# Last many-head stage of a two-layer decoder: order of scores, last turned group and output matmuls

## What was changed

In stage 4, for all halves but the last, the fourth group of a half is turned behind the scores of the next half and no longer in front of them; the output matmuls go behind `part0` or `part2` of that next half, and ScalarE's copy of their result goes behind its own `part0` or `part2`. The copy of the fourth group, which was ScalarE's, now is VectorE's, behind the first of the next half's maxima; ScalarE copies groups 1, 2, 5 and 6 where it copied 1, 3, 5 and 7. The exponentials of a fourth group wait until the fourth group of the half before has been turned.

```diff
-        ACT_TURNS = {1: (3, 7), 3: (3, 7), 4: (1, 3, 5, 7)}
+        ACT_TURNS = {1: (3, 7), 3: (3, 7), 4: (1, 2, 5, 6)}
...
+        def overtaken(U, j):
+
+            return stage(U) in (4,) and (U % PAIRS, j) != (PAIRS - 1, 1)
...  TensorE, half(U, j)
                     scores(U, j)
                 elif f == 0 and j == 0:
                     scores0(U)
-                if attends(Z):
+                if overtaken(Z, k):
+                    turn_probs(Z, 4 * k + 3)
+                elif attends(Z):
                     probs_times_values(Z, k)
...
                 dense(U, 2 * j)
                 (part0, part2)[j](U)
+                if overtaken(Z, k):
+                    probs_times_values(Z, k)
                 if f in ATT:
                     turn_probs(U, 4 * j)
...  TensorE, part1 (and the same with 1 and 7 in part3)
-                if attends(U):
+                if attends(U) and not overtaken(U, 0):
                     turn_probs(U, 3)
...  VectorE, half(U, j)
                 f = stage(U)
+                Z, k = earlier(U, j)
                 if f in ATT:
                     for n in range(4 * j, 4 * j + 4):
                         maxima(U, n)
+                        if n == 4 * j and overtaken(Z, k):
+                            copy_probs(Z, 4 * k + 3)
...  VectorE, part1 (and the same with 1 and 7 in part3)
-                if attends(U):
+                if attends(U) and not overtaken(U, 0):
                     copy_probs(U, 3)
...  ScalarE, exps(U, n)
                 act.wait_ge(mx_done, 8 * att(U) + n + 1)
+                if n % 4 == 3 and overtaken(*earlier(U, n // 4)):
+                    Z, k = earlier(U, n // 4)
+                    act.wait_ge(*full("pT", Z, 4 * k + 3))
...  ScalarE, half(U, j)
-                if attends(Z):
+                if attends(Z) and not overtaken(Z, k):
                     copy_out(oT[k][:], "O", Z, k)
                 if j == 1 and f in (3, 4):
                     part2(U)
...
                     (part0, part2)[j](U)
+                if overtaken(Z, k):
+                    copy_out(oT[k][:], "O", Z, k)
                 if f in ATT:
                     exps(U, 4 * j + 2)
                     copy_probs(U, 4 * j)
```

More of the change, by code:

```diff
@@ L828, in part3 @@
                     center(3)
-                if attends(U):
+                if attends(U) and not overtaken(U, 1):
                     turn_probs(U, 7)
```

## What the kernel has to compute

```python
qh = split_heads(_proj(q, ln_q_w, ln_q_b, w_q, b_q))
kh = split_heads(_proj(k, ln_k_w, ln_k_b, w_k, b_k))
vh = split_heads(_proj(v, ln_v_w, ln_v_b, w_v, b_v))
...
bq = _rotary(bq)
bk = _rotary(bk)
p = jnp.einsum('bhnqd,bhnkd->bhnqk', bq, bk) / jnp.sqrt(jnp.asarray(hd, bq.dtype))
p = jnp.where(mask, p, jnp.finfo(p.dtype).min)
a = jax.nn.softmax(p, axis=-1)
o = jnp.einsum('bhnqk,bhnkd->bhnqd', a, bv)
...
return _proj(o, ln_o_w, ln_o_b, w_o, b_o)
```

## Where the time went without the edit

| | |
|---|---|
| median of 3 runs | 805.96 us (805.84 to 806.11) |
| the profiled execution | 808.89 us, its span 807.1 us |
| TensorE matmul (PE) | 771.3 us, 96% of the span |
| VectorE (DVE) | 502.7 us, 62% |
| ScalarE (ACT) | 422.6 us, 52% |
| GpSimd (POOL) | 312.7 us, 39% |
| mean granted TensorE clock | 0.994 |
| the changed stage | from about 502 to 655 us of the span |

### Profiler output for the unedited kernel

How to read it: one execution, slowest core, us unless ns; L and a number is a source line. 1 busy time by engine, 2 the same in 40 slices (tenths; PEclk the granted TensorE clock), 3 DMA queues, 4 the chain that set the end, 5 groups by cost and what they waited for, 6 DMA issues and landing times.

```text
span 807.1 us, 16936 instructions
## 1 busy us (share of the span) xinstructions
PE 771.3 (96%) x6093; PEld 624.1 (77%) x6093; DVE 502.7 (62%) x1386; ACT 422.6 (52%) x1254; POOL 312.7 (39%) x441
## 2 busy tenths in 40 slices
PE   7999999999999999999999999999999989999998
PEld 6887777777788888877777777777777767878876
DVE  4675677677622343147667766677788886566655
ACT  2445677677532223337776766666655676423320
POOL 3232222222233222323222226566678744616550
PEclk9999999999999999999999999999999999999999
DMA  8902233422052236000000003000000001235538
GB/s 315 374 2 73 73 81 112 100 73 74 1 144 73 73 80 138 14 0 2 2 1 2 1 2 118 15 14 15 14 15 28 27 28 39 81 85 166 159 118 312
DMA packets 57569, 61.46 MB, mean 76 GB/s; under 512 B 21296, under 2 KB 48176, under 8 KB 56464
## 3 DMA queue, kind: packets, MB, share of 16 engines
q1 hardware_dynamic: 54080, 51.03, 21.2%
q0 software_dynamic: 3408, 9.34, 3.4%
HBM read 31.10 MB, written 29.27 MB: 75 GB/s over the span
## 4 chain that ended last, share of the span: by engine, by line
PE 65%; ACT 11%; DVE 7%; POOL 6%; issue 5%; DMA 2%; another core or an unknown queue 1%; SPq 1%; POOLq 0%; DVEq 0%
PE pj L368 11%; PE pj L361 8%; PE pj L454 8%; PE ov L530 7%; PE sc L517 7%; ACT pr L1461 6%; PE sc L443 6%; POOL routed_y L1721 5%; PE ov L465 4%; PE sc L438 3%; PE pj L355 3%; DVE mx L980 2%; PE ov L368 2%; ACT qT L1468 1%
## 5 line engine op out<-in xcount | busy, mean ns | idle before, releaser
L1461 ACT ACTIVATE pr<-sc,mx 128x128 f32<-128x128 f32 x768 | 214.6, 414 | 84.3 <-DVE mx L980 84.3
L980 DVE TENSOR_REDUCE mx<-sc 128x4 f32<-128x512 f32 x192 | 119.2, 683 | 41.1 <-PE sc L443 41.0
L454 PE MATMUL pj<-idn,pr 128*128 128x128 f32 x768 | 120.5, 281 | 15.2 <-ACT pr L1461 10.7
L454 PEld LDWEIGHTS pj<-idn,pr 128*128 128x128 f32 x768 | 88.1, 143 | 42.6 <-issue 20.0
L987 DVE COPY pT<-pj 128x512 f32<-128x512 f32 x128 | 87.3, 686 | 38.0 <-PE pj L454 37.4
L1647 POOL TENSOR_SCALAR ve<-mv 128x2 f32<-128x2 f32 x40 | 14.1, 351 | 191.0 <-DVE mv L926 190.0
L1479 ACT ACTIVATE hT<-sc,vecs 128x256 f32<-128x256 f32 x64 | 30.4, 474 | 90.6 <-PE sc L517 90.6
L517 PE MATMUL sc<-xnT,W 128*128 128x256 f32 x256 | 64.1, 380 | 0.0
L530 PE MATMUL ov<-W,hT 128*128 128x256 f32 x256 | 60.5, 381 | 0.0
L1663 POOL TENSOR_SCALAR kM<-kraw,vecs 128x256 f32<-128x256 f32 x64 | 34.8, 558 | 62.5 <-ACT kraw L1447 62.5
L443 PE MATMUL sc<-kM,qT 32*128 32x256 f32 x768 | 55.0, 400 | 0.2 <-ACT hT L1479 0.2
(11 more groups left out here) (225 smaller groups left out, 1522.9 us busy)
## 6 DMA issues: line engine op xcount, KB each, us to landing
sorted_x<-more_xT SPq DMA_DIRECT2D x15, 1152.0 KB, 7.6
kM<-sorted_x SPq DMA_DIRECT2D x39, 129.0 KB
cT<-in_ctxT SPq DMA_DIRECT2D x16, 256.0 KB, 3.4
W<-in_w SPq DMA_DIRECT2D x2, 1024.0 KB, 12.8
cT<-in_ctx SPq DMA_DIRECT2D x8, 256.0 KB, 3.0
W<-in_w_gu SPq DMA_DIRECT2D x1, 2048.0 KB, 9.0
hT<-routed_y SPq DMA_DIRECT2D x8, 256.0 KB, 6.0
out_x<-X SPq DMA_DIRECT2D x8, 256.0 KB, 4.0
```

What stands on the lines that cost most here:

```text
L454: last = tr(bank[b][:, i * S:(i + 1) * S], pr[n % 4][:, i, :], idn[:])
L980: v.tensor_reduce(mx[n % 4][:], four(b), AX.X, ALU.max, negate=True).then_inc(mx_done, 1)
L1461: last = a(pr[n % 4][:, i, :], bank[b][:, i * S:(i + 1) * S], ACT.Exp, bias=mx[n % 4][:, i:i + 1])
```

## Expected

TensorE was taken to bound the last many-head stage; 0.6 us saved in each of eight units (4.8 us), less 2.3 us for 15 added changes between narrow and full matmuls, gave -2.5 us: 803.5 us, range 801.2 to 806.8.

## Timing with the edit

Faster: a run takes 1.0% less time than it did.

The median fell from 805.96 us to 797.73 us (795.65 to 798.94); the ratio to the kernel before is 0.9898 with a 95% interval of 0.9877 to 0.9919. That is 8.2 us, where 2.5 us was forecast.

The account below looks back on a forecast made before the run.

Parts of the forecast that it names:

- first halves can only lose: First halves on TensorE: no gain was counted there, only about 0.15 us each for one more change between narrow and full matmuls.
- scores which come sooner: Second halves: with the output copy following the query's, the maxima can start 0.43 us sooner; the sum gave this no term.
- ScalarE's output copy holds up the key projection in each second half: Second halves: the key projection awaits the turned query's bank, emptied after the output copy; removing this stall saves 0.44 us per unit.
- the output matmuls fill a stall of 0.16 us between the turned heads and the second half's first turned group: TensorE, second halves: 1.01 us of output matmuls placed between turned heads and group 4 take away 0.16 us per unit.
- one more change between narrow and full matmuls costs about 0.15 us in each of 15 halves: TensorE: separating scores from output matmuls adds one such change per half, estimated at about 0.15 us, 2.3 us in all.
- only the idle time between matmuls, plus something hidden, can be won: Last many-head stage: every matmul stays, so only 5.85 us between them, plus what start-to-start distances hide, can be won.
- VectorE's extra copy and the later output copy might cost 0.6 us more per unit than is saved: Delayed exponentials and turned-group copies stall TensorE 0.6 us more per unit than saved: about 809 us; slower had chance 0.20.

## Afterwards

### Why the prediction was right in direction and wrong in size

The main cause of the 8.2 us: TensorE bounds the last many-head stage, and the stage, from the start of its first mask matmuls to the start of its last output matmuls, fell from 172.01 to 164.63 us with the same 1579 matmuls, because TensorE stands far less for banks and tiles that ScalarE and VectorE release in the order of their own lists (its listed waits for them in the stage fell from 6.5 to 1.2 us). Of the 7.4 us, 2.9 came with ScalarE's output copy moved behind its copies of the turned query and heads, and nothing else changed; 1.2 more with the output matmuls also behind the first projection, a gain of the stage that the time of that kernel did not show (803.02 us, against 800.83 us with ScalarE's copy alone); 3.2 more with the scores ahead of the last turned group and that group's copy on VectorE, which need each other. The rest of the 8.2 us lies outside the stage, where both kernels run the same instructions. It was not traced to a cause, and it is smaller than what lies between the medians of the kernel before in its three series (805.96, 805.6 and 803.8 us).

A half is the stretch from the mask matmuls of one sequence to those of the next; a unit has a first and a second one. Late halves are those beside which the routing of tokens runs. The sum forecast for the eight second halves 4.8 us won and 1.2 us given back, and for seven first halves 1.05 us given back. Measured with the whole change: 5.0 us won in the second halves (with the group that moved out of the first half of the stage into the last one counted), and 2.4 us won in the first halves. Two steps failed: that first halves can only lose, and that scores which come sooner were named but added nothing to the sum.

- **That ScalarE's output copy holds up the key projection in each second half: right.** Moving that one copy in the kernel before made six of the eight second halves 0.48 or 0.49 us shorter (11.64 to 11.15 us, say) and the kernel 0.5% faster (ratio 0.9951, 0.9930 to 0.9973). The prediction had 0.44 us for this.
- **That the output matmuls fill a stall of 0.16 us between the turned heads and the second half's first turned group, and that one more change between narrow and full matmuls costs about 0.15 us in each of 15 halves, 2.3 us in all: right size, wrong count.** In second halves the two cancelled, as in the sum: with the output matmuls also in that place an early second half took 10.43 us, with ScalarE's copy alone 10.42 us. In early first halves, where no such stall is filled, the price showed: from 9.54 to 9.65 us, or 9.68 us without the sooner scores. But it lengthened two or three of the seven first halves only, by 0.2 to 0.3 us in all. The Trainium skill, "TensorEngine Tiling (Array Packing)", section "Key Properties", says that changing the tiling mode drains TensorE; the trace fits this, with 0.11 to 0.14 us for one more such change.
- **That first halves can only lose: wrong.** The sum had for them only that price, 1.05 us lost. With the output work moved and nothing else they got 1.1 us shorter in all, since the three late ones got 0.39 to 0.57 us shorter each (11.72 to 11.33 us, say); ScalarE's copy alone had left them as they were. In the late halves VectorE copies turned group 0 only behind its work on the query and on the ranks. With the output matmuls behind both, these results come sooner against group 0: its copy began 2.49 us after the start of that group's turns before, 2.01 us after it with the output work moved alone, and 2.04 us after it with the whole change, although VectorE then has one more copy ahead of it.

The kernel before, a late first half on TensorE, turn group 0 and the output that waits; then VectorE's copy of group 0:

```profile
617.30 0.64 PE L454 MATMUL pj<-idn,pr 128*128 128x128 f32 x4
...
620.52 0.66 PE L474 MATMUL pj<-idn,oT 128*128 128x128 f32 x4 [0.42 <-DVE pT L987]
```

```profile
617.49 0.17 DVE L1140 TENSOR_TENSOR spots<-pj,picked 128x16 f32<-128x16 f32 x1 [0.49 <-PE pj L642]
...
619.79 0.68 DVE L987 COPY pT<-pj 128x512 f32<-128x512 f32 x1
```

The kernel after, the same half: group 0, the output without a wait, and the copy; VectorE no longer waits for the ranks.

```profile
612.48 0.66 PE L458 MATMUL pj<-idn,pr 128*128 128x128 f32 x4
...
615.26 0.66 PE L478 MATMUL pj<-idn,oT 128*128 128x128 f32 x4
```

```profile
611.57 0.17 DVE L1148 TENSOR_TENSOR spots<-pj,picked 128x16 f32<-128x16 f32 x1
...
614.52 0.68 DVE L995 COPY pT<-pj 128x512 f32<-128x512 f32 x1
```

- **The sooner scores stood in the prediction without a price in the sum: the largest miss, 3.2 us together with the new shares of copies.** Of this, 1.7 us lie in the last unit and 1.5 us in the second halves of the others (10.43 to 10.33 us, 11.15 to 10.96 us); the 1.5 us were not traced to one wait. The last unit has no next projections to lie between the turned groups, so in its first half the last group waited 0.80 us ahead of the scores for a bank that ScalarE was still copying (below, the kernel before). Only kernels that put the scores ahead of that group got this back: its first half took 7.46, 7.71 and 7.85 us, against 8.67 to 8.69 us in those that left it there. Where the change was made with ScalarE's output copy at its old place it took 8.57 us, because TensorE stood 1.25 us there for another bank that ScalarE had yet to empty.

```profile
662.83 0.63 PE L454 MATMUL pj<-idn,pr 128*128 128x128 f32 x4
664.26 0.65 PE L454 MATMUL pj<-idn,pr 128*128 128x128 f32 x4 [0.80 <-ACT pT L1447]
664.75 1.03 PE L438 MATMUL sc<-mb,idnb 128*128 128x512 bf16 x4
```

- **That only the idle time between matmuls, plus something hidden, can be won: right, but the hidden part was left without a number.** Idle time in the stage gave 5.1 us (7.96 to 2.89 us), and TensorE's busy time another 2.3 us with the same matmuls. The Trainium skill, "Perfetto Trace Analysis", section "Identifying the Most-Contended Engine", says that the matmul busy share is not a good measure of how close a kernel is to roofline; the trace fits this, since the 95% of the stage in which TensorE was busy before (164.05 of 172.01 us) held a third of the gain.
- **That VectorE's extra copy and the later output copy might cost 0.6 us more per unit than is saved: real dangers, not here.** With the output copy left at its old place in ScalarE's list the change takes 809.72 us (ratio 1.0053); with the output work and the shares of copies changed but without the sooner scores the kernel stays at 805.17 us (ratio 1.0002).

### What to carry to other kernels

Where one engine bounds a stage and is "95% busy", lay out the distances from start to start over a whole unit of each kind, the last one too, and ask of every group that starts late which in-order list releases its bank: moving one copy in ScalarE's list, and nothing on TensorE, gave 2.9 us here. A move on the bounding engine and the matching move in the engines that empty its banks belong together: without its move in ScalarE's list the change left the stage at 177.27 us, 12.6 us longer than with it. A new cost and a stall that it fills are counted together, half by half: here they cancelled in second halves and the cost showed bare only in a few first ones.

### What the runs showed of the hardware

The lengths of halves repeat to 0.02 us from kernel to kernel where no instruction of theirs changed (9.54, 9.54 and 9.53 us), but whole executions spread by 1% (801.85 to 810.28 us in 31 of the kernel before), and the spread follows the mean granted clock: 19 executions of the kernel before on one chip had spans of 800.2 to 802.0 us at 0.998 to 1.000 and of 803.4 to 807.1 us at 0.992 to 0.996. In the traces the clock is lost outside the stage, which ran at 1.00 in every kernel. Windows of the kernel before, behind the stage (columns as for the stage above):

```profile
680.00:681.00 1.00, 0.51 (x5) 0.55 (x6) 0.93 (x4) 0.74 (x2) 0.00 (x0) 1.00 0.00 0
681.00:682.00 1.00, 1.00 (x5) 0.82 (x4) 0.93 (x11) 0.83 (x2) 0.74 (x2) 0.56 0.00 0
682.00:683.00 1.00, 1.00 (x4) 0.76 (x3) 0.90 (x7) 1.00 (x1) 0.76 (x4) 0.50 0.00 0
683.00:684.00 1.00, 1.00 (x4) 0.82 (x3) 0.93 (x9) 0.05 (x1) 0.87 (x1) 0.50 0.00 0
684.00:685.00 1.00, 1.00 (x4) 0.83 (x4) 0.48 (x3) 0.39 (x1) 0.82 (x1) 0.74 0.38 132
```

TensorE had just waited 0.68 us for the heads, worked on, and then ran at 0.50, that is 1.2 GHz, until it was back at 2.4 GHz in the stretch from 685 us. In the run with the old shares of copies TensorE waited 1.4 us once in this part, and the 30 us from 670 us ran at 1.00; so a wait, even a longer one, does not always bring it. Because the stage itself was spared, its length, from one trace each, shows what an order of instructions does there; the time of the kernel can still go the other way, as it did where the output work was moved without the sooner scores (stage 1.2 us shorter than with ScalarE's copy alone, kernel 2.2 us longer, and its part behind the stage partly at 0.90).
